# A per-image attention stage: the broadcast of w and the transpose of z done with VectorE's 32x32 block transposes

## The chip, the cores and the metric

The kernel runs on one core of a Trainium2 chip. The core's engines each work through their own instruction list and meet at semaphores: TensorE (PE, with its weight loads PEld), VectorE (DVE), ScalarE (ACT), GpSimd (POOL) and SyncE (SP), which issues all transfers here. The metric is the time of one execution on the device, in microseconds (us).

## What is computed

```python
def reference(x, W_qkv, b_qkv, W_proj, b_proj, codebook, bias):   # x: 16 x 256 x 32 x 32
    ...
    x = x + attention(_gn(x))      # _gn: group norm over 32 groups of 8 channels
    x = x + conv(_gn(x))           # 7 x 7 depthwise, weights looked up in a codebook
    return x

def attention(v):                  # 8 heads of 32 channels, n = 1024 positions
    p = W_qkv @ v + b_qkv          # q = k = v = p
    att = softmax(p_h @ p_h.T * n ** -0.5)      # 32 x 32 per head
    return W_proj @ (att @ p_h) + b_proj
```

The kernel never forms p. With the Gram matrix G of an image's normalised channels (256 x 256), the scores are W G W^T plus terms from the bias: with m the mean of a channel times W plus bias (called w), N w_d w_e is added per head. The rest of the attention collapses into one 256 x 256 matrix per image (nT), which is multiplied with the image (x1).

## The kernel before

The 16 images go through a first stage one after the other, software-pipelined over two images: step i does image i's scores (stage a) and the output products of image i-1 (stage b), and prepares image i+1. A second stage, the convolution, starts when all images are done; the change doesn't touch it. Steps 0 to 3 and 13 to 16 are written out, steps 4 to 12 run in a loop. Each engine's order is the order of the code in its own `step` function; there is no scheduler. Matrices of 256 rows are held as two halves of 128 partitions (CH = 2).

TensorE in a step: `columns` (L922, w from the mean, 12 tiny products), the Gram matrix in f16 (L940, two halves), `x1(0)` (L957, output products of image i-1, four pieces x1(0) to x1(3), each in two groups), four transposes of z (L981), the broadcast of w (L985: ones times a diagonal matrix, so that every partition gets the row w), x1(1), U = Gram x Wq^T (L992), half of x1(2), S = Wq U (L1002), the rest of x1(2), half of x1(3), transposes of image i+1 (L889, two of four), the rest of x1(3), the product with the softmax (L1016, "BT"), the other transposes, and the N products (L1025). The weights of f32 products are loaded twice, so 4 products show as 8.

VectorE in a step: w from the products (L725, L737), the statistics of image i+1 (L654), the low half of the Gram matrix (L749: z = half of the diagonal blocks plus the low part), group statistics of image i+1 (L640 to L625), `whole_gram` (L760: Gram = z + z^T, z^T from TensorE's transposes), the bias with the head mask (L782), the scale and shift of image i+1 (`image_norm`, L630 to L674), the mean cut into three bf16 parts (L645 to L649), the sums of squares of image i-2 (L685), then the softmax: the add of bias and S (L792), the maximum (L793, L794), and after ScalarE's exponentials the reciprocal and scaling (L796, L798). Behind them come the low parts of image i+1 (`split_lo`, L701), the weighted sum of w by the softmax (L809, gives aw), and nT (L821, L822).

ScalarE in a step: the diagonal of w (L539), copies of the Gram halves (L547), `copy_out(0)` (L521: a finished x1 to yT), w's broadcast row out of PSUM (L552), copy_out(1), U (L555), normalising image i+1 (`normalise`, L495, two halves), the exponentials (L561), `split_hi` (L501), copy_out(2) and (3), BT (L569), split_hi again, and the copy of aw (L574).

GpSimd, once copy_out(3) of an image is done, squares it (L424) and folds it in three halvings (L415), and takes the power -1/2 of the variance (L409) as soon as L625 has given it: `image_norm` waits for that. Image 0's squares stand ahead of GpSimd's loop, those of images 1 to 13 inside it. SyncE loads image i+3 when image i is normalised.

Of the kernel before, what the change touches and what calls it, by code (L numbers as in the profile page):

```python
# [37 lines left out]
P = 128  # L38
# [40 lines left out]
STAT_LINKS, PARTS_LINKS, MIX_LINKS, SOFT_LINKS, TABLE_LINKS = 11, 4, 1, 3, 9  # L79
# [40 lines left out]
def build(nc, x, wqT, wq, wpT, bq, bp, cbias, book, ident_d, mask_d, spread_d, edge_d, out):  # L120
    ctx = ExitStack()
    with ctx:
# [15 lines left out]
        ident, mask, ones = sb("ident", [P, P]), sb("mask", [P, P]), sb("ones", [P, P])  # L138
# [17 lines left out]
        z_sb, gram, u_sb, bt_sb = (halves(carve(CH * C)) for _ in range(4))  # L156
# [16 lines left out]
        w_bc = soft_room[:, 1, :]  # L173
        shifts = soft_room[:, :, :].rearrange("p u (c b) -> p u c b", b=B)
        diag = sb("diag", [P, CH, P])
# [75 lines left out]
        zt_done, gram_out, w_ready, w_out = sem("zt_done"), sem("gram_out"), sem("w_ready"), sem("w_out")  # L251
        cols_done, diag_ready, wbc_done, wbc_out = sem("cols_done"), sem("diag_ready"), sem("wbc_done"), sem("wbc_out")
# [49 lines left out]
        def _(sp):  # L302
# [185 lines left out]
        def _(act):  # L488
# [22 lines left out]
            def step(i, cycle, turn):  # L511
# [3 lines left out]

                def copy_out(j):
# [18 lines left out]
                def diagonal():  # L535

                    act.wait_ge(w_ready, i + 1)
                    for h in range(CH):
                        ins = nc.scalar.activation(diag[:, h, :], ident[:, :], ACT.Copy, scale=wcol[:, h:h + 1])  # L539
                    ins.then_inc(diag_ready, 1)  # L540

                if stage_b:
                    diagonal()
# [4 lines left out]
                if not stage_b:  # L548
                    diagonal()
# [23 lines left out]
                act.wait_ge(aw_ready, i + 1)  # L573
                nc.scalar.activation(aw_all[:, :, i], aw, ACT.Copy).then_inc(aw_kept, 1)  # L574
# [22 lines left out]
        def _(dve):  # L597
# [65 lines left out]
            def image_norm(i, turn):  # L663
# [10 lines left out]
                V.tensor_tensor(mu, mu0, back_t[:, 1, 0:CH], ALU.mult).then_inc(mu_ready, 1)  # L674
                dve.wait_ge(mu_ready, i + 1)
# [43 lines left out]
            def step(i, cycle, turn):  # L719
# [10 lines left out]
                if not stage_a:  # L730
                    V.scalar_tensor_tensor(beta[:, :, :], CW[:, 0:CH * B].rearrange("p (h b) -> p h b", h=CH), 1.0 / N,
                                           mean_bp[:, :, :], ALU.mult, ALU.add).then_inc(beta_ready, 1)
                if stage_a:
# [3 lines left out]
                    V.tensor_tensor(wcol, w0, bq_sb, ALU.add).then_inc(w_ready, 1)  # L737
                if only(i, B):
# [13 lines left out]

                if more and stage_b:
# [3 lines left out]
                def whole_gram():  # L757

                    dve.wait_ge(zt_done, i + 1)
                    V.tensor_tensor(gram, GB[:, :].rearrange("p (h c) -> p h c", h=CH), z_sb, ALU.add).then_inc(gram_out, 1)  # L760


# [6 lines left out]
                if only(i, 0):  # L769
                    whole_gram()  # L770
                elif stage_a:
# [3 lines left out]
                if stage_a and stage_b:  # L775
                    whole_gram()
                if stage_a:

                    dve.wait_ge(w_out, i + 1)
                    soft.start(i)  # L780
                    for h in range(CH):
# [5 lines left out]
                if not only(i, 0, 1, B):  # L787
                    sum_squares(i - 2)
                if stage_a:
                    dve.wait_ge(s_done, i + 1)  # L790
                    dve.wait_ge(wbc_out, i + 1)
                    soft.link(V.tensor_tensor(att, SN[:, 0:C].rearrange("p (h e) -> p h e", h=CH), diag[:, :, :], ALU.add))  # L792
# [6 lines left out]
                    ins.then_inc(att_ready, 1)  # L799
                if more:  # L800
                    split_lo(i + 1, 0)
                    split_lo(i + 1, 1)
                if stage_a:

                    dve.wait_ge(att_ready, i + 1)
                    if stage_b:
                        dve.wait_ge(aw_kept, i)
                    for h in range(CH):
# [303 lines left out]
```

## Time and profile before

| | before |
|---|---|
| median of 3 runs (lowest, highest) | 515.36 us (515.09, 515.41) |
| the profiled execution, its span | 515.29 us, 513.5 us |
| TensorE, its weight loads, busy | 491.5 us (96%), 431.8 us (84%) |
| VectorE, ScalarE, GpSimd busy | 419.9 us (82%), 325.3 us (63%), 204.6 us (40%) |
| chain that ended last | PE 87%, DVE 4%, ACT 2%, DMA 2% |
| granted TensorE clock | 0.998 |
| transfers | 41.89 MB, mean 82 GB/s |
| VectorE idle ahead of image 0's L630 | 1.30 us, ended by GpSimd's L409 |

The profile shows one execution. The first stage ends at about 310 us of the span. Lengths of matrix products are modelled ends: those of neighbouring groups overlap, so how long a group holds TensorE is read from one group's start to the next one's. Small VectorE and ScalarE instructions in a row also overlap by some tens of nanoseconds.

### The profile page before, as it was taken

Reading aid. Unit: us, or ns where it says so; the run is one execution under the profiler, and the core shown is the slowest. Engines: PE = TensorE matmul, PEld = TensorE weight load, DVE = VectorE, ACT = ScalarE, POOL = GpSimd, SP = SyncE. Lnnn points to the kernel's source line nnn. Section 1 sums busy time; section 2 is a strip of 40 time slices with the busy share of each in tenths; the row PEclk is TensorE's granted clock in tenths of the full one; section 3 lists DMA queues with packets and bytes.
Section 4 is the critical chain, followed back from the end, with each engine's and each line's share of the span. In section 5 each row is a group of like instructions: output and inputs, shape, how many; then the busy total and the mean of one; then the engine's idle time right before and its main releaser. Section 6 shows DMA issues by size and latency. Waiting matters only on the chain.

```text
span 513.5 us, 10846 instructions
## 1 busy us (share of the span) xinstructions
PE 491.5 (96%) x3498; PEld 431.8 (84%) x3498; DVE 419.9 (82%) x1132; ACT 325.3 (63%) x842; POOL 204.6 (40%) x113
## 2 busy tenths in 40 slices
PE   2899899999999999999999999999999999999995
PEld 2578678778877878878887778999999999999994
DVE  4876977877887787788778538599999999999995
ACT  1456267456556646745654736688888888878860
POOL 3101552553464265256336427624161433335220
PEclk9999999999999999999999999999999999999999
DMA  7732022022022102202000001125344371734336
GB/s 252 166 106 78 5 84 81 2 83 82 8 76 82 45 36 82 82 0 82 0 2 1 0 17 22 55 70 158 112 113 128 97 205 46 198 101 124 114 114 153
DMA packets 52805, 41.89 MB, mean 82 GB/s; under 512 B 12146, under 2 KB 46526, under 8 KB 52766
## 3 DMA queue, kind: packets, MB, share of 16 engines
q1 hardware_dynamic: 52780, 41.57, 28.1%
q8 instruction: 14, 0.23, 0.2%
q14 instruction: 11, 0.09, 0.1%
HBM read 24.63 MB, written 17.05 MB: 81 GB/s over the span
## 4 chain that ended last, share of the span: by engine, by line
PE 87%; DVE 4%; ACT 2%; DMA 2%; POOL 1%; issue 1%; SPq 1%; DVEq 0%; POOLq 0%
PE bank L957 20%; PE bank L1062 11%; PE bank L1064 10%; PE bank L1063 9%; PE bank L940 9%; PE bank L1025 6%; PE bank L889 5%; PE bank L992 5%; PE bank L1002 3%; PE bank L1016 3%; PE bank L902 2%; PE bank L981 1%; PE bank L985 1%; DVE yT L863 1%; ACT band L508 1%
## 5 line engine op out<-in xcount | busy, mean ns | idle before, releaser
L508 ACT ACTIVATE band<-bank,edge 128x192 f32<-128x192 f32 x488 | 153.7, 530 | 30.6 <-PE bank L1064 25.2
L468 POOL TENSOR_TENSOR yT<-yT,soft_room 128x2048 f32 (+3 forms) x20 | 66.4, 3327 | 103.8 <-DMA soft_room<-shift_rows 103.1
L1062 PE MATMUL bank<-yT,band 128*128 (+1 forms) x512 | 104.0, 285 | 0.2 <-DVE nt_room L861 0.2
L1064 PE MATMUL bank<-yT,band 128*128 (+1 forms) x512 | 99.0, 275 | 0.0
L424 POOL TENSOR_TENSOR band<-yT 128x2048 f32 (+1 forms) x14 | 50.4, 3600 | 116.3 <-ACT yT L521 116.3
L1063 PE MATMUL bank<-yT,band 128*128 (+1 forms) x512 | 95.6, 268 | 0.0
L957 PE MATMUL bank<-nt_room,band 128*128 128x256 f32 x352 | 84.6, 380 | 0.5 <-ACT yT L521 0.5
L863 DVE TENSOR_TENSOR yT<-yT,weights 128x512 f32 x64 | 82.5, 1290 | 0.0
L1062 PEld LDWEIGHTS bank<-yT,band 128*128 128x128 f32 x512 | 77.4, 191 | 1.9 <-issue 0.5
L1063 PEld LDWEIGHTS bank<-yT,band 128*128 128x128 f32 x512 | 77.8, 192 | 0.0
L1064 PEld LDWEIGHTS bank<-yT,band 128*128 128x128 f32 x512 | 77.8, 192 | 0.0
L957 PEld LDWEIGHTS bank<-nt_room,band 128*128 128x128 f32 x352 | 64.9, 190 | 9.0 <-ACT yT L521 0.9
L521 ACT ACTIVATE yT<-bank 128x512 f32 (+1 forms) x64 | 39.2, 646 | 42.7 <-PE bank L957 42.6
L415 POOL TENSOR_TENSOR band<-band 128x1024 f32<-128x1024 f32 (+2 forms) x42 | 57.0, 1357 | 3.3
L865 DVE TENSOR_TENSOR yT<-yT,nt_room 128x512 f32 x64 | 55.6, 870 | 2.2
L701 DVE SCALAR_TENSOR_TENSOR band<-bank,band 128x512 f16<-128x512 f32 x64 | 41.1, 685 | 15.2 <-ACT band L501 14.0
L940 PE MATMUL bank<-band 128*128 128x512 f16 (+1 forms) x256 | 51.7, 352 | 0.1
L861 DVE TENSOR_TENSOR nt_room<-bank,weights 128x512 f32<-128x512 f32 x64 | 43.8, 684 | 6.3 <-PE bank L1064 3.9
L940 PEld LDWEIGHTS bank<-band 128*128 128x128 f16 x256 | 23.4, 97 | 22.2 <-DVE band L701 1.8
L957 PE MATMUL bank<-nt_room,yT 128*128 128x256 f32 x160 | 38.5, 379 | 0.0
L501 ACT ACTIVATE band<-bank 128x512 f16<-128x512 f32 x64 | 34.6, 597 | 3.1 <-PE bank L889 3.1
L539 ACT ACTIVATE diag<-ident,columns_room 128x128 f32<-128x128 f32 x32 | 11.1, 394 | 37.0 <-DVE columns_room L737 37.0
(117 smaller groups left out, 726.5 us busy)
## 6 DMA issues: line engine op xcount, KB each, us to landing
out<-yT SPq DMA_DIRECT2D x15, 1024.0 KB, 5.7
yT<-in_x SPq DMA_DIRECT2D x10, 1024.0 KB, 5.4
band<-in_x SPq DMA_DIRECT2D x5, 1024.0 KB, 5.4
weights<-table_rows SPq DMA_DIRECT2D x16, 256.0 KB, 3.4
soft_room<-shift_rows SPq DMA_DIRECT2D x16, 128.0 KB, 6.0
band<-in_x SPq DMA_DIRECT2D x2, 512.0 KB, 4.5
out<-yT SPq DMA_DIRECT2D x2, 512.0 KB, 3.8
taps<-book_wide SPq DMA_DIRECT2D x12, 24.5 KB
```

What stands on the lines that cost most here:

```text
L415: ins = pool.tensor_tensor(sq[:, :, 0:half_rows], sq[:, :, 0:half_rows], sq[:, :, half_rows:2 * half_rows], ALU.add)
L424: pool.tensor_tensor(sq, own, own, ALU.mult).then_inc(squared, 1)
L468: return pool.tensor_tensor(own, own, shifts[:, u, chans, images].rearrange("p c b -> p b c").unsqueeze(3) .to_broadcast([P, images.stop - ...
L508: ins = nc.scalar.activation(dst, src, ACT.Copy, scale=keep)
L861: V.tensor_tensor(scaled[q % 2], CONV[q][:, :].rearrange("p (c b h) -> p b c h", b=B, h=HG), scale, ALU.mult)\
L863: V.tensor_tensor(own, own, shift, ALU.add).then_inc(add_link, 1)
L865: V.tensor_tensor(own, own, scaled[q % 2], ALU.add).then_inc(sum_ready, 1)
L940: ins = T.matmul(GRAM[h][:, h * P:2 * C], xcT[:, k, 0, h * P:(h + 1) * P], xcT[:, k, :, :].rearrange("p t c -> p (t c)")[:, h * P:2 * C], ...
L957: ins = T.matmul(X1[b][:, g * C:(g + 1) * C], xc[last][:, k, (2 * j + g) * P:(2 * j + g + 1) * P], nT[:, k, :], start=(k == 0), stop=(k == ...
L1062: T.matmul(dst[:, c, :, :], band[:, par, CB + ch, :], src, start=True, stop=False)
L1063: T.matmul(dst[:, c, :, 1:HG], band[:, par, 2 * CB + ch, :], src[:, :, 0:HG - 1], start=False, stop=False)
L1064: ins = T.matmul(dst[:, c, :, 0:HG - 1], band[:, par, ch, :], src[:, :, 1:HG], start=False, stop=True)
```

## The change

- The transpose of z goes: with Gram = z + z^T, U is made of z alone, S of that U, and VectorE adds the transpose of the scores, head by head, in the softmax (`flipped`, a block transpose of 128 x 256 and a second add). Both terms of the bias are symmetric, so half of it is added ahead of that.
- The broadcast of w through TensorE goes, with ScalarE's diagonal and its copy out of PSUM: VectorE's block transpose of the column w repeated 32 times (`w_rows`) gives each head's 32 partitions the row of w. The bias is then only written on the diagonal blocks, four instructions on 32 partitions each; the head mask is loaded into both halves of the tile `bias` once.
- The weighted sum of w by the softmax (`weigh_rows`) is four products of 32 partitions and one sum, and moves a step later: for image i-1 it stands ahead of image i's softmax, for the last image behind it. ScalarE's copy of aw moves with it, to just ahead of the exponentials.
- The mean's parts (`mean_parts`) move from ahead of the softmax to behind the maximum, while ScalarE takes the exponentials.
- On TensorE U follows x1(0), x1(1) is cut around S in place of x1(2); on ScalarE copy_out(1) moves behind U's copy, which puts it between U and normalising.

```diff
-            z_sb, gram, u_sb, bt_sb = (halves(carve(CH * C)) for _ in range(4))
+            z_sb, u_sb, bt_sb = (halves(carve(CH * C)) for _ in range(3))
+            flipped = carve(CH * C)[:, 0:CH * P]
...
-                             (mask[:, :], mask_d), (bq_sb, bq), (bp_sb, bp), (cb_sb, cbias),
+                             (bias[:, :, :], mask_d.unsqueeze(1).to_broadcast([P, CH, P])), (bq_sb, bq), (bp_sb, bp), (cb_sb, cbias),
...
@@ ScalarE, step
-                if stage_b:
-                    diagonal()
                 for h in range(CH):
                     act.wait_ge(gram_done, i * 2 + h + 1)
...
                 copy_out(0)
-                act.wait_ge(wbc_done, i + 1)
-                nc.scalar.activation(w_bc, CW[:, C:2 * C], ACT.Copy, scale=float(N)).then_inc(w_out, 1)
-                copy_out(1)
                 act.wait_ge(u_done, i + 1)
                 nc.scalar.activation(u_sb, UX[:, :].rearrange("p (h c) -> p h c", h=CH), ACT.Copy).then_inc(u_out, 1)
+                copy_out(1)
                 if more:
                     normalise(i + 1, nxt, 0)
                     normalise(i + 1, nxt, 1)
+                if stage_b:
+                    keep_aw(i - 1)
                 act.wait_ge(nmax_ready, i + 1)
...
@@ VectorE, step
+                    dve.wait_ge(w_ready, i + 1)
+                    V.transpose(w_rows[:, turn, :, :], wcol.unsqueeze(2).to_broadcast([P, CH, HEAD])).then_inc(rows_ready, 1)
...
-                if stage_a and stage_b:
-                    whole_gram()
                 if stage_a:
 
-                    dve.wait_ge(w_out, i + 1)
...
-                    for h in range(CH):
-                        ins = V.scalar_tensor_tensor(diag[:, h, :], w_bc[:, h * P:(h + 1) * P], wcol[:, h:h + 1],
-                                                     mask[:, :], ALU.mult, ALU.add)
-                    ins.then_inc(wbc_out, 1)
+                    dve.wait_ge(rows_ready, i + 1)
+                    for p0 in range(0, P, HEAD):
+                        own = slice(p0, p0 + HEAD)
+                        ins = V.scalar_tensor_tensor(bias[own, :, own], w_rows[own, turn, :, :], N / 2.0,
+                                                     wcol[own, :].unsqueeze(2).to_broadcast([HEAD, CH, HEAD]), ALU.mult, ALU.mult)
+                    ins.then_inc(bias_ready, 1)
                 if more:
                     image_norm(i + 1, nxt)
...
+                    if stage_b:
+                        weigh_rows(i - 1, (turn + 2) % 3)
+                    if not only(i, 0, 1):
+                        sum_squares(i - 2)
                     dve.wait_ge(s_done, i + 1)
...
+                    soft.link(V.tensor_tensor(att, SN[:, 0:C].rearrange("p (h e) -> p h e", h=CH), bias[:, :, :], ALU.add))
+                    soft.link(V.transpose(flipped, att.rearrange("p h e -> p (h e)")))
+                    soft.link(V.tensor_tensor(att, att, flipped.rearrange("p (h e) -> p h e", h=CH), ALU.add))
                     soft.link(V.tensor_reduce(smax, att, AX.X, ALU.max))
                     V.tensor_scalar(nmax, smax, -SCALE, None, ALU.mult).then_inc(nmax_ready, 1)
+                    if more:
+                        mean_parts(i + 1)
                     dve.wait_ge(exp_done, i * 2 + 2)
...
+                def weigh_rows(image, at):
...
+                    for p0 in range(0, P, HEAD):
+                        own = slice(p0, p0 + HEAD)
+                        ins = V.tensor_tensor(w_att[own, :, :], att[own, :, own], w_rows[own, at, :, :], ALU.mult)
...
+                    V.tensor_reduce(aw, w_att, AX.X, ALU.add).then_inc(aw_ready, 1)
...
@@ TensorE, step
                 pe.wait_ge(z_out, i * 2 + 2)
                 for m in range(CH):
                     for k in range(CH):
-                        ins = T.transpose(GB[:, m * C + k * P:m * C + (k + 1) * P], z_sb[:, k, m * P:(m + 1) * P], ident[:, :])
-                ins.then_inc(zt_done, 1)
-
-                pe.wait_ge(diag_ready, i + 1)
-                T.matmul(CW[:, C:2 * C], ones[:, :], diag[:, :, :].rearrange("p h c -> p (h c)"), start=True, stop=True)\
-                    .then_inc(wbc_done, 1)
-                x1(1)
...
+                        ins = T.matmul(UX[:, m * C:(m + 1) * C], z_sb[:, k, m * P:(m + 1) * P], wqT_sb[:, k, :],
                                        start=(k == 0), stop=(k == CH - 1))
                 ins.then_inc(u_done, 1)
-                x1(2, range(0, 1))
+                x1(1, range(0, 1))
...
                 ins.then_inc(s_done, 1)
-                x1(2, range(1, 2))
+                x1(1, range(1, 2))
+                x1(2)
                 x1(3, range(0, 1))
```

ScalarE in step 3, from the copies of the Gram halves to BT. Names are those of the tiles' rooms: `yT<-bank` is a copy_out, `soft_room<-bank` w's broadcast row, `band<-bank 128x512` U and later BT, the 128x1024 pair normalising. Before:

```order
L547 ACTIVATE band<-bank 128x256 x2
L521 ACTIVATE yT<-bank 128x256x2
L552 ACTIVATE soft_room<-bank 128x256
L521 ACTIVATE yT<-bank 128x256x2
L555 ACTIVATE band<-bank 128x512
L495 ACTIVATE band<-yT,columns_room 128x1024 x2
L561 ACTIVATE soft_room,columns_room<-soft_room,columns_room 128x128 x2
L501 ACTIVATE band<-bank 128x2x256 x2
L521 ACTIVATE yT<-bank 128x256x2 x2
L569 ACTIVATE band<-bank 128x512
```

With the change:

```order
L546 ACTIVATE band<-bank 128x256 x2
L529 ACTIVATE yT<-bank 128x256x2
L549 ACTIVATE band<-bank 128x512
L529 ACTIVATE yT<-bank 128x256x2
L498 ACTIVATE band<-yT,columns_room 128x1024 x2
L522 ACTIVATE aw_all<-columns_room 128x2
L558 ACTIVATE soft_room,columns_room<-soft_room,columns_room 128x128 x2
L504 ACTIVATE band<-bank 128x2x256 x2
L529 ACTIVATE yT<-bank 128x256x2 x2
L566 ACTIVATE band<-bank 128x512
```

The copy of w's row is gone, copy_out(1) stands behind U's copy and so right ahead of normalising, and the small copy of aw stands between normalising and the exponentials.

VectorE in step 3, from the last instruction of `image_norm` to behind the maximum; `columns_room` holds all small columns. Before:

```order
L674 TENSOR_TENSOR columns_room<-columns_room,back_t 128x2
L645 CAST columns_room<-columns_room 128x2
L646 TENSOR_TENSOR columns_room<-columns_room 128x2
L647 CAST columns_room<-columns_room 128x2
L648 TENSOR_TENSOR columns_room<-columns_room 128x2
L649 CAST columns_room<-columns_room 128x2
L685 TENSOR_REDUCE squares<-band 128x4x4 x2
L792 TENSOR_TENSOR soft_room<-bank,diag 128x256
L793 TENSOR_REDUCE columns_room<-soft_room 128x2
L794 TENSOR_SCALAR columns_room<-columns_room 128x2
L796 RECIPROCAL columns_room<-columns_room 128x2
```

With the change:

```order
L671 TENSOR_TENSOR columns_room<-columns_room,back_t 128x2
L761 TENSOR_TENSOR soft_room<-soft_room 32x64 x4
L764 TENSOR_REDUCE columns_room<-soft_room 128x2
L685 TENSOR_REDUCE squares<-band 128x4x4 x2
L798 TENSOR_TENSOR soft_room<-bank,bias 128x256
L799 STREAM_TRANSPOSE band<-soft_room 128x256
L800 TENSOR_TENSOR soft_room<-soft_room,band 128x256
L801 TENSOR_REDUCE columns_room<-soft_room 128x2
L802 TENSOR_SCALAR columns_room<-columns_room 128x2
L642 CAST columns_room<-columns_room 128x2
L643 TENSOR_TENSOR columns_room<-columns_room 128x2
L644 CAST columns_room<-columns_room 128x2
```

The five instructions of the mean's parts have left the place ahead of the sums of squares for the one behind the maximum; the weighing of the image before stands where they were, and a transpose and a second add stand between the add and the maximum.

## Rows read from the trace of the kernel before

**Rows 1.** TensorE's timeline: start us, length, engine, line, operation, tiles, count, [idle].

```profile
32.56 1.97 PE L1025 MATMUL bank<-band,weights 128*128 128x256 f32 x8
...
161.85 1.97 PE L1025 MATMUL bank<-band,weights 128*128 128x256 f32 x8
...
166.99 1.89 PE L957 MATMUL bank<-nt_room,band 128*128 128x256 f32 x8
168.72 0.60 PE L981 MATMUL bank<-ident,band 128*128 128x128 f32 x4
169.15 0.60 PE L985 MATMUL bank<-diag,ones 128*128 128x256 f32 x2
...
173.90 1.15 PE L1002 MATMUL bank<-band,weights 128*128 128x128 f32 x8
...
176.61 1.04 PE L889 MATMUL bank<-ident,band 128*128 128x128 f32 x8
...
180.09 1.97 PE L1025 MATMUL bank<-band,weights 128*128 128x256 f32 x8
...
289.50 1.97 PE L1025 MATMUL bank<-band,weights 128*128 128x256 f32 x8
```

**Rows 2.** ScalarE's timeline in the same image.

```profile
169.01 0.63 ACT L521 ACTIVATE yT<-bank 128x512 f32 x1 [1.44 <-PE bank L957]
...
173.73 2.36 ACT L495 ACTIVATE band<-band,columns_room 128x1024 f32<-128x1024 f32 x2
176.20 0.40 ACT L561 ACTIVATE soft_room<-soft_room,columns_room 128x128 f32<-128x128 f32 x1
...
177.25 1.08 ACT L501 ACTIVATE band<-bank 128x512 f16<-128x512 f32 x2 [0.17 <-PE bank L889]
178.22 1.17 ACT L521 ACTIVATE yT<-bank 128x512 f32 x2
```

**Rows 3.** VectorE's timeline in the same image.

```profile
164.97 0.16 DVE L737 TENSOR_TENSOR columns_room<-columns_room 128x2 f32<-128x2 f32 x1
...
167.83 0.28 DVE L749 SCALAR_TENSOR_TENSOR band<-bank,band 128x128 f32<-128x128 f32 x1
...
168.84 0.43 DVE L616 SCALAR_TENSOR_TENSOR dev<-columns_room,stat_t 128x32 f32<-128x32 f32 x1
...
170.66 0.60 DVE L782 SCALAR_TENSOR_TENSOR diag<-soft_room,columns_room,mask 128x128 f32<-128x128 f32 x2
171.28 0.18 DVE L630 TENSOR_SCALAR back<-columns_room 128x32 f32<-128x32 f32 x1
...
172.64 0.17 DVE L645 CAST columns_room<-columns_room 128x2 bf16<-128x2 f32 x1
...
173.55 0.68 DVE L685 TENSOR_REDUCE squares<-band 128x128 f32 x2
175.09 0.42 DVE L792 TENSOR_TENSOR soft_room<-bank,diag 128x256 f32<-128x256 f32 x1 [0.86 <-PE bank L1002]
```

**Rows 4.** GpSimd's timeline in the same image: folds of the squares, then the power.

```profile
165.01 4.22 POOL L415 TENSOR_TENSOR band<-band 128x1024 f32<-128x1024 f32 x3
170.22 1.02 POOL L409 TENSOR_TENSOR columns_room<-columns_room 128x4 f32<-128x4 f32 x1 [0.99 <-DVE columns_room L625]
```

**Rows 5.** Timelines of GpSimd and VectorE in image 2.

```profile
53.85 2.35 POOL L415 TENSOR_TENSOR band<-band 128x1024 f32<-128x1024 f32 x1
...
53.92 2.31 DVE L737 TENSOR_TENSOR columns_room<-columns_room 128x2 f32<-128x2 f32 x1
```

**Rows 6.** VectorE's timeline, steady image: a transpose of 64 columns.

```profile
168.34 0.25 DVE L621 STREAM_TRANSPOSE stat_t<-stat 128x64 f32<-128x64 f32 x1
```

**Rows 7.** VectorE's timeline in image 0.

```profile
21.05 0.68 DVE L654 BATCH_NORM_STATS2 bn<-yT 128x6 f32<-128x512 f32 x1
...
22.50 0.20 DVE L640 BATCH_NORM_AGGREGATE stat<-bn 128x2 f32<-128x12 f32 x1
```

**Rows 8.** TensorE's timeline in image 15.

```profile
305.50 1.13 PE L1016 MATMUL bank<-weights,soft_room 128*128 128x256 f32 x4 [0.21 <-DVE soft_room L798]
```

More of the change, by code:

```diff
@@ L137, in build @@
         taps = sb("taps", [PARTS * TAPS, SLOTS, C], BF16)
-        ident, mask, ones = sb("ident", [P, P]), sb("mask", [P, P]), sb("ones", [P, P])
+        ident, ones = sb("ident", [P, P]), sb("ones", [P, P])
         squares = sb("squares", [P, 4, C // CH // 32, CH, B])
@@ L172, in build @@
         att = halves(soft_room[:, 0, :])
-        w_bc = soft_room[:, 1, :]
+        w_rows = soft_room[:, 1, 0:3 * CH * HEAD].rearrange("p (t h e) -> p t h e", t=3, h=CH)
+        w_att = soft_room[:, 1, 3 * CH * HEAD:4 * CH * HEAD].rearrange("p (h e) -> p h e", h=CH)
         shifts = soft_room[:, :, :].rearrange("p u (c b) -> p u c b", b=B)
-        diag = sb("diag", [P, CH, P])
+        bias = sb("bias", [P, CH, P])
         bn = sb("bn", [P, CH, 2, 6])
@@ L514, in step, with keep_aw @@
                 nxt = (turn + 1) % 3
+                def keep_aw(image):
+                    act.wait_ge(aw_ready, image + 1)
+                    nc.scalar.activation(aw_all[:, :, image], aw, ACT.Copy).then_inc(aw_kept, 1)
                 def copy_out(j):
@@ L572, in step @@
                     split_hi(i + 1, 3)
-                act.wait_ge(aw_ready, i + 1)
-                nc.scalar.activation(aw_all[:, :, i], aw, ACT.Copy).then_inc(aw_kept, 1)
+                if only(i, B - 1):
+                    keep_aw(i)
                 if only(i, 3):
@@ L674, in image_norm, with mean_parts @@
                 V.tensor_tensor(mu, mu0, back_t[:, 1, 0:CH], ALU.mult).then_inc(mu_ready, 1)
+            def mean_parts(i):
                 dve.wait_ge(mu_ready, i + 1)
@@ L730, in step @@
                 if not stage_a:
-                    V.scalar_tensor_tensor(beta[:, :, :], CW[:, 0:CH * B].rearrange("p (h b) -> p h b", h=CH), 1.0 / N,
-                                           mean_bp[:, :, :], ALU.mult, ALU.add).then_inc(beta_ready, 1)
+                    V.tensor_tensor(beta[:, :, :], CW[:, 0:CH * B].rearrange("p (h b) -> p h b", h=CH), mean_bp[:, :, :],
+                                    ALU.add).then_inc(beta_ready, 1)
                 if stage_a:
@@ L751, in half_gram @@
                     ins.then_inc(z_out, 1)
+                def weigh_rows(image, at):
+                    if not only(image, 0):
+                        dve.wait_ge(aw_kept, image)
+                    for p0 in range(0, P, HEAD):
+                        own = slice(p0, p0 + HEAD)
+                        ins = V.tensor_tensor(w_att[own, :, :], att[own, :, own], w_rows[own, at, :, :], ALU.mult)
+                    ins.then_inc(w_att_ready, 1)
+                    dve.wait_ge(w_att_ready, image + 1)
+                    V.tensor_reduce(aw, w_att, AX.X, ALU.add).then_inc(aw_ready, 1)
                 if more and stage_b:
@@ L768, in step @@
                     ins = image_sums(nxt, QUARTERS[3:])
-                if only(i, 0):
-                    whole_gram()
-                elif stage_a:
+                if stage_a and stage_b:
                     half_gram(1)
@@ L799, in step @@
                     ins.then_inc(att_ready, 1)
+                    soft.end()
                 if more:
@@ L802, in step @@
                     split_lo(i + 1, 1)
-                if stage_a:
+                if only(i, B - 1):
                     dve.wait_ge(att_ready, i + 1)
-                    if stage_b:
-                        dve.wait_ge(aw_kept, i)
-                    for h in range(CH):
-                        ins = V.tensor_tensor_reduce(diag[:, h, :], att[:, h, :], w_bc[:, h * P:(h + 1) * P], 1.0, 0.0,
-                                                     ALU.mult, ALU.add, aw[:, h:h + 1])
-                    ins.then_inc(aw_ready, 1)
-                    soft.end()
+                    weigh_rows(i, turn)
                 if more:
@@ L832, in _ @@
             image_norm(0, 0)
+            mean_parts(0)
             weight_parts(V, Chain(dve, wq_link, 2 * (PARTS - 1)), wqT_parts, wqT_sb, wrest[0:2], wq_ready)
@@ L913, in columns @@
                     if stage_b:
-                        pe.wait_ge(wbc_out, i)
+                        pe.wait_ge(w_ready, i)
                     if stage_a:
```

29 lines of the change are left out of this document (6 added, 23 removed).

## The prediction, made before the change was run

> **What bounds the kernel now.** I read the page's busy shares first, then TensorE's timeline over one image of the first stage, then the other engines' timelines over the same stretch, taking the start of the N products (L1025) as the mark of an image. From 161.85 to 180.09, 18.24 us, TensorE issues one group after the other with no idle [rows 1]: it is the bound. From image 0's mark at 32.56 to image 14's at 289.50 there are 14 gaps, 256.94 us [rows 1]. Fourteen times 18.24 is 255.3; the other 1.65 us are one event, in image 2: L737, two numbers wide and normally 0.16 us, took 2.31, because GpSimd's L415 had begun 0.07 us earlier and L737 came out only as that 2.35 us piece ended [rows 5]. In the steady images L737 (164.97) slips in 0.04 us ahead of L415 (165.01) [rows 3, 4].
>
> The other engines are nearly as tight. VectorE stood idle 0.86 us before the softmax add L792 [rows 3]. ScalarE works almost without a wait from normalising (173.73) through exponentials, splits and copies, 0.17 us at 177.25 the longest [rows 2]. So removing TensorE work can gain little before another route is the bound; the question is which.
>
> **TensorE's own saving.** The four z transposes and the broadcast product run from 168.72 to 169.59 (0.43 to the second, and 0.60 less the 0.16 us by which a group's recorded end overlaps the next) [rows 1]: 0.87 us per image. Its floor is 17.37 us.
>
> **The ScalarE route.** x1(0) starts 5.14 us after the mark (166.99) [rows 1]. S started 6.91 us after that; without transposes (0.43), broadcast (0.44) and x1(1), one of the eight-pass groups of 1.73 us (166.99 to 168.72), it starts 4.31 us after it, at mark + 9.45. S itself is 1.15 − 0.16 = 0.99, so it ends at + 10.44. Now only the first half of x1(1) stands before S; its second half ends 0.87 later, at + 11.31. ScalarE's copy of a finished x1 starts 0.29 after it (169.01 against 168.72) and lasts 0.63 [rows 1, 2]: + 12.23. Before, normalising started as soon as U was copied; now it waits for this copy. It takes 2.36 us, begun 0.11 before its predecessor's recorded end (177.25 + 1.08 against 178.22 shows such an overlap): ends at + 14.48 [rows 2]. The moved 0.22 us copy of aw adds about 0.02 net beyond the overlaps: exponentials at + 14.50.
>
> TensorE reaches image i+1's transposes at + 11.31 + 1.73 + 0.87 = + 13.91, but they need that normalised image: they start at + 14.53 and TensorE idles 0.6 us. From there to the next mark took 176.61 to 180.09, 3.48 [rows 1], all of it TensorE work still there: next mark at **+ 18.01**. ScalarE agrees: from exponentials (176.20) to the end of copy_out(3) (178.22 + 1.16 = 179.38) took 3.18, less the 0.17 wait and 0.10 of overlap, so 2.91 [rows 2]; + 17.41, and after 0.6 of copying the next mark can follow at + 17.97.
>
> **The VectorE route.** Added at its start is the w transpose, as wide as L621, 0.25 us [rows 6], with its wait about 0.28. The half Gram ended at 168.11, mark + 6.26 [rows 3], so U's input is there at + 6.54 against U's turn at + 6.87: covered; without that cover it costs up to 0.28. L616 began at 168.84 and lasted until 169.27, while GpSimd's folds ended at 169.23 (165.01 + 4.22) [rows 3, 4]: it was held by them, and the 0.28 mostly falls into that; I take + 0.1. From there to L630 (171.28) nothing on VectorE counted but GpSimd's power (170.22 to 171.24) [rows 3, 4]; the removed Gram addition and L782 lay in its shadow, and the four quarter-width bias instructions go there. No row has their shape; 64 columns alone are 0.25 (L621) [rows 6], two 128-column L782 took 0.60 together [rows 3]; four cost 0.3 to 1.7 (four of L616's 0.43), I take 0.7, and up to 1.2 is hidden. mean_parts took 172.64 to 173.55, 0.91; it moves into the exponentials (some 0.9 long) [rows 2, 3], also hidden, at a risk of 0.1. The new weighing, four quarters and a 64-column sum, is 0.66 + 0.25 = 0.9 by the same rows: it exactly refills the place. The removed weighted sums at the end of the image lay beside splits waiting for ScalarE. So the add can start where it could before, 174.23 (175.09 − 0.86), plus at most 0.1: mark + 12.3 to + 12.5. S is there by then, so the idle 0.86 is used up. From add to exponentials was 1.11 (176.20) [rows 2, 3]; the new transpose of 256 columns and the second add come on top. The add's like is L792, 0.42 + 0.03 [rows 3]; for the transpose, 0.25 at 64 columns plus 192 at L792's rate is 0.45, bounds 0.25 to 0.7. Sum 2.0: exponentials at **+ 14.3 to + 14.5**, a tie with ScalarE's + 14.50. Every 0.1 us by which VectorE is later costs 14 x 0.1 = 1.4 us.
>
> **L737 and GpSimd.** The mark now follows copy_out(3) by 18.01 − 17.41 = 0.60, before by 0.71 (180.09 − 179.38); L737 keeps its 3.12 to the mark (164.97 − 161.85) [rows 1 to 3]. GpSimd's start hangs on copy_out(3). So L737 comes about 0.1 earlier against L415 than now: margin 0.14 instead of 0.04. Image 2's GpSimd work stands outside its loop and ran 0.1 earlier; there the margin would turn from − 0.07 to about + 0.03. I count the event as gone.
>
> **First and last image; constants.** In image 0 the Gram addition and the wait for the transposes vanish between L654's end (21.73) and L640 (22.50): the statistics of image 1 start at about 21.65 [rows 7], 0.85 earlier, and normalising, which waits on them, and with it the mark moves as much. In image 15, which has no successor, the 0.87 goes in full, and so does the wait for att_ready before L1016 (0.21 idle + 0.16 modelled end) [rows 8]: 1.24. The second stage follows it unchanged. The mask's load doubles by 64 KB; VectorE's wait for GpSimd's power at the start (1.30 idle, in the table) covers it, else 0.8 us at the table's mean 82 GB/s.
>
> **Sum**, against the profiled execution's 515.29 (0.07 under the median): − 0.85; 14 x 18.01 = 252.1 for 256.94, − 4.8; − 1.24. That gives 508.4.
>
> **Rivals.**
> - *VectorE becomes the bound* (0.17): a 0.7 us transpose, or slow quarters, exponentials 0.2 to 0.5 late, period 18.2 to 18.5: 511 to 515.3. For it: the tie. Against: its known rows only just reach the tie from above.
> - *L737 is caught in every image* (0.09), the slower side. If the next mark follows copy_out(3) by over 0.74 us, L737 comes behind L415's start and waits 2.15 us, with VectorE's idle no longer there to soak any of it up: 1.65 (as image 2 paid) to 2.1 per image, 531 to 538. Four caught images already give a loss. For it: image 2, and a present margin of 0.04. Against: the mark comes closer to copy_out(3). One to three caught images (0.05): 510 to 515.
> - *The bias quarters and GpSimd's power exclude each other* (0.06): the quarters read two operands from SBUF while the power runs, and L737 shows that such a pair can stand still for each other. Then three quarters wait until 171.24 and push L630 by about 0.5: exponentials 0.5 later than the tie, period 18.5, 515.29 − 0.85 + (14 x 18.5 − 256.94) − 1.24 = 515.3. Against it: L782 also reads two operands from SBUF and ran from 170.66 to 171.26 inside the power's 170.22 to 171.24, neither stretched [rows 3, 4]; only GpSimd's wide pieces held L737 and L616. The Trainium skill ("SBUF — State Buffer", Who interferes with whom) says that a VectorE instruction with two SBUF inputs and a GpSimd instruction that reads SBUF share a port as an exclusive lock, held for the whole instruction. L737 agrees with that, L782 beside the power does not.
> - *TensorE stays the bound* (0.05): normalising is early enough, 17.37 per image: 515.29 − 0.85 − 13.8 − 1.24 = 499.4.
> - *The change moves the order but the steady images stay at 18.24*: 515.29 − 0.85 − 1.65 − 1.24 = 511.5, inside the first rival.
>
> **How the numbers follow.** The forecast, 506 to 511, has 0.58. A difference under 0.2%, about 1 us, can't be told from none. Under 514.3 lie the forecast, TensorE's case, most of VectorE's (0.14) and some of the rest: 0.79 faster; 0.07 the same, VectorE's upper end and half of the power's; 0.14 slower, L737's case and what is left. The range 504 to 516.5 leaves out TensorE's case below and L737's above.
>
> **What would show it.** Right: marks 18.0 apart; TensorE idle about 0.6 before the transposes of the next image, released by ScalarE's normalising; no idle of VectorE before the softmax add; U without a wait; L737 at 0.16 to 0.25 throughout. VectorE's rival: ScalarE idle before the exponentials, released by the new maximum. L737's: 2.3 us on it in many images. Wrong altogether: marks at 17.4, or a wait for z before U.

## The result and the profile after

The changed kernel takes 512.50 us (512.23 to 513.24), the kernel before 515.38 beside it: a ratio of 0.9942, 95% interval 0.9930 to 0.9954. It is 2.9 us faster; 7.0 were forecast. The profiled execution is that of 512.23 us, its span 510.4. TensorE is busy for 480.5 us (before 491.5), VectorE for 435.3 (419.9), ScalarE for 305.2 (325.3), GpSimd for 204.8 (204.6).

TensorE's timeline after: the marks (now L1020) of images 0, 1, 2, 14 and 15, and a steady image from mark to mark; the rows that answer to [rows 1].

```profile
31.70 1.97 PE L1020 MATMUL bank<-band,weights 128*128 128x256 f32 x8
...
49.66 1.97 PE L1020 MATMUL bank<-band,weights 128*128 128x256 f32 x8
...
69.56 1.97 PE L1020 MATMUL bank<-band,weights 128*128 128x256 f32 x8
...
159.74 1.97 PE L1020 MATMUL bank<-band,weights 128*128 128x256 f32 x8
...
170.18 3.62 PE L962 MATMUL bank<-nt_room,band 128*128 128x256 f32 x16
174.26 1.09 PE L894 MATMUL bank<-ident,band 128*128 128x128 f32 x8 [0.47 <-ACT band L498]
175.19 1.03 PE L962 MATMUL bank<-nt_room,band 128*128 128x256 f32 x4
...
176.92 1.04 PE L894 MATMUL bank<-ident,band 128*128 128x128 f32 x8
177.79 1.97 PE L1020 MATMUL bank<-band,weights 128*128 128x256 f32 x8
...
285.95 1.97 PE L1020 MATMUL bank<-band,weights 128*128 128x256 f32 x8
...
302.42 1.99 PE L1020 MATMUL bank<-band,weights 128*128 128x256 f32 x8 [0.69 <-ACT band L566]
```

The reader is to see three things. A steady image takes 18.05 us (159.74 to 177.79) in place of 18.24. TensorE is no longer the bound: it waits 0.47 us ahead of the next image's transposes, for ScalarE's normalising (L498); read from the groups' starts, 16 products in 3.45 us from 170.18 on, it stands still for 0.63. And from 49.66 to 69.56, image 1 to 2, it is still 19.90 us, where the trace of before has 19.88 (50.80 to 70.68). Put together, in us of the two spans:

| stretch | before | after | change | forecast |
|---|---|---|---|---|
| up to image 0's mark | 32.56 | 31.70 | -0.86 | -0.85 |
| marks of image 0 to 14 | 256.94 | 254.25 | -2.69 | -4.8 |
| mark of image 14 to 15 | 17.82 | 16.47 | -1.35 | -1.24 |
| mark of image 15 to the first conv product (L1062, now L1057) | 13.03 | 14.19 | +1.16 | 0 |
| from there to the end of VectorE's last add | 188.86 | 189.48 | +0.62 | 0 |

Of the 3.8 us between forecast and profiled execution, 1.9 are image 2's event, 1.8 the last two lines, and about 0.2 is 13 steps of 18.03 in the mean for 18.01.

ScalarE's timeline in the same image [rows 2]:

```profile
171.33 0.64 ACT L529 ACTIVATE yT<-bank 128x512 f32 x1 [2.21 <-PE bank L962]
171.85 2.35 ACT L498 ACTIVATE band<-band,columns_room 128x1024 f32<-128x1024 f32 x2
...
174.20 0.39 ACT L558 ACTIVATE soft_room<-soft_room,columns_room 128x128 f32<-128x128 f32 x1
...
175.93 1.16 ACT L529 ACTIVATE yT<-bank 128x512 f32 x2
177.12 0.60 ACT L566 ACTIVATE band<-bank 128x512 f32<-128x512 f32 x1
```

copy_out(1) (171.33) waits for the second half of x1(1) and normalising follows it; it ends at 174.20, mark + 14.46, and the exponentials start there. copy_out(3) ends at 177.09; the copy of BT (L566), which the N products wait for, starts 0.03 behind that, and the next mark follows 0.07 behind its end: 0.70 behind copy_out(3).

VectorE's timeline in the same image [rows 3], with the new operations: bias quarters (L785), weighing (L761), the add and the block transpose (L798, L799).

```profile
167.95 0.90 DVE L785 SCALAR_TENSOR_TENSOR bias<-soft_room,columns_room 32x64 f32<-32x64 f32 x4
169.18 0.18 DVE L627 TENSOR_SCALAR back<-columns_room 128x32 f32<-128x32 f32 x1 [0.32 <-POOL columns_room L412]
...
170.41 0.90 DVE L761 TENSOR_TENSOR soft_room<-soft_room 32x64 f32<-32x64 f32 x4
...
172.06 0.42 DVE L798 TENSOR_TENSOR soft_room<-bank,bias 128x256 f32<-128x256 f32 x1
172.51 0.45 DVE L799 STREAM_TRANSPOSE band<-soft_room 128x256 f32<-128x256 f32 x1
...
173.91 0.17 DVE L802 TENSOR_SCALAR columns_room<-columns_room 128x2 f32<-128x2 f32 x1
...
180.91 0.16 DVE L737 TENSOR_TENSOR columns_room<-columns_room 128x2 f32<-128x2 f32 x1
```

GpSimd's timeline in the same image [rows 4]:

```profile
168.12 1.02 POOL L412 TENSOR_TENSOR columns_room<-columns_room 128x4 f32<-128x4 f32 x1 [1.01 <-DVE columns_room L622]
...
180.95 2.36 POOL L418 TENSOR_TENSOR band<-band 128x1024 f32<-128x1024 f32 x1
```

The maximum is ready at 174.08, 0.12 us ahead of the exponentials, so VectorE is as near to the bound as ScalarE. The quarters start 0.17 ahead of GpSimd's power and run beside it for 0.7 us at 0.22 each. L737 still slips in 0.04 ahead of L418 (180.91 against 180.95): the margin did not grow. Image 2, from the timelines of GpSimd, VectorE and TensorE [rows 5]:

```profile
52.71 4.21 POOL L418 TENSOR_TENSOR band<-band 128x1024 f32<-128x1024 f32 x3
52.78 2.31 DVE L737 TENSOR_TENSOR columns_room<-columns_room 128x2 f32<-128x2 f32 x1
...
58.36 1.99 PE L986 MATMUL bank<-weights,band 128*128 128x256 f32 x8 [1.67 <-DVE band L751]
```

L737 comes 0.07 us late, stands still for the whole of a GpSimd piece, and U waits for what is behind it. Behind image 15's mark come VectorE's `second_means` (group means and deviations) and the second stage; first the timelines of VectorE, GpSimd and TensorE in the kernel before:

```profile
310.95 1.18 DVE L616 SCALAR_TENSOR_TENSOR dev<-columns_room,stat_t 128x32 f32<-128x32 f32 x1
...
313.14 0.19 DVE L716 TENSOR_TENSOR shift_cols<-beta,back_t 128x32 f32<-128x32 f32 x1
...
313.52 1.04 POOL L461 TENSOR_TENSOR band<-yT 128x512 f32<-128x512 f32 x1 [1.44 <-ACT yT L521]
...
338.99 0.48 PE L1062 MATMUL bank<-yT,band 128*128 x2 [0.15 <-DVE nt_room L861]
```

After, from the same engines' timelines and GpSimd's, in order of time:

```profile
305.29 2.36 POOL L459 TENSOR_TENSOR band<-band 128x1024 f32<-128x1024 f32 x1
306.05 1.65 DVE L613 SCALAR_TENSOR_TENSOR dev<-columns_room,stat_t 128x32 f32<-128x32 f32 x1
...
308.62 1.04 POOL L464 TENSOR_TENSOR band<-yT 128x512 f32<-128x512 f32 x1 [0.97 <-ACT yT L529]
308.71 0.99 DVE L716 TENSOR_TENSOR shift_cols<-beta,back_t 128x32 f32<-128x32 f32 x1
...
309.73 5.28 DVE L695 TENSOR_SCALAR band<-bank,edge 128x192 f32<-128x192 f32 x16
...
315.07 0.34 PE L907 MATMUL bank<-taps,weights 96*128 96x192 bf16 x2 [0.99 <-DVE band L695]
...
329.77 4.08 POOL L471 TENSOR_TENSOR yT<-yT,soft_room 128x2048 f32 x1 [3.40 <-DMA soft_room<-shift_rows]
329.81 4.59 DVE L868 TENSOR_TENSOR yT<-yT,weights 128x512 f32 x1
...
335.88 0.48 PE L1057 MATMUL bank<-yT,band 128*128 x2 [0.78 <-DVE nt_room L866]
```

Two small VectorE instructions of `second_means`, each 0.2 us where nothing is in their way, end with GpSimd's work on the squares: L459, a fold of image 14's, at 307.65, and L464, squares of image 15's, at 309.66. Before, only L616 was held. VectorE comes to it 3.63 us behind image 15's mark in both kernels, but GpSimd's fold starts 2.87 behind the mark, 2.40 before (309.72 in the trace of before), so it holds VectorE 0.47 longer; and by that L716, which stood 0.38 ahead of GpSimd's next piece before (313.14 against 313.52), now comes 0.09 behind it. The bands (L695) start 7.31 behind the mark instead of 6.04, and TensorE waits 0.99 us for them. The second stage is TensorE's except at one place: VectorE's add L868 is held for a shift of 4.08 us, and TensorE waits 0.78 us for a bank, 0.15 before.

### The profile page after: what moved, and what is told of

Its sections match the earlier page's. It is cut to its first block, busy times and chain, and to the rows that moved or that the text cites. A ratio compares the mean times of both kernels' runs of the same rounds, so it can differ in the third digit from the quotient of the medians.

```text
span 510.4 us, 10690 instructions
## 1 busy us (share of the span) xinstructions
PE 480.5 (94%) x3402; PEld 418.6 (82%) x3402; DVE 435.3 (85%) x1212; ACT 305.2 (60%) x794; POOL 204.8 (40%) x113
## 4 chain that ended last, share of the span: by engine, by line
PE 52%; POOL 16%; ACT 13%; DVE 9%; issue 6%; DMA 2%; SPq 1%; POOLq 1%; DVEq 0%; ACTq 0%
PE bank L1057 11%; PE bank L1059 10%; PE bank L1058 10%; POOL band L427 6%; POOL band L418 6%; PE bank L962 6%; ACT band L498 5%; PE bank L945 3%; PE bank L1020 3%; ACT yT L498 2%; PE bank L894 2%; ACT yT L529 2%; POOL columns_room L412 2%; PE bank L986 2%; PE bank L907 2%
## 5 line engine op out<-in xcount | busy, mean ns | idle before, releaser
L1057 PE MATMUL bank<-yT,band 128*128 (+1 forms) x512 | 104.0, 285 | 0.8 <-DVE nt_room L866 0.8
L962 PE MATMUL bank<-nt_room,band 128*128 128x256 f32 x352 | 83.0, 380 | 0.5 <-ACT yT L529 0.5
L868 DVE TENSOR_TENSOR yT<-yT,weights 128x512 f32 x64 | 81.9, 1280 | 0.0
L1057 PEld LDWEIGHTS bank<-yT,band 128*128 128x128 f32 x512 | 77.5, 191 | 2.5 <-issue 1.2
L418 POOL TENSOR_TENSOR band<-band 128x1024 f32<-128x1024 f32 (+2 forms) x42 | 56.9, 1354 | 3.3
L546 ACT ACTIVATE band<-bank 128x256 f32<-128x256 f32 x32 | 12.3, 383 | 63.7 <-PE bank L945 63.7
```

The costliest lines, as they stand in the source:

```text
L418: ins = pool.tensor_tensor(sq[:, :, 0:half_rows], sq[:, :, 0:half_rows], sq[:, :, half_rows:2 * half_rows], ALU.add)
L868: V.tensor_tensor(own, own, shift, ALU.add).then_inc(add_link, 1)
L962: ins = T.matmul(X1[b][:, g * C:(g + 1) * C], xc[last][:, k, (2 * j + g) * P:(2 * j + g + 1) * P], nT[:, k, :], start=(k == 0), stop=(k == ...
L1057: T.matmul(dst[:, c, :, :], band[:, par, CB + ch, :], src, start=True, stop=False)
```

## The experiments

Each expectation says itself what its letters (A to F) stand for; they change from one to the next. The kernel before ran beside every group, at 515.39 and 515.42 us.

**1. Image 2's event.** The sum that L737 adds goes to PSUM instead of SBUF, so that L737 reads only one operand from SBUF.

```diff
-                    mix.link(small_sum(w0, 0))
+                    mix.link(small_sum(CW[:, C:C + CH], 0))
...
-                    V.tensor_tensor(wcol, w0, bq_sb, ALU.add).then_inc(w_ready, 1)
+                    V.tensor_tensor(wcol, CW[:, C:C + CH], bq_sb, ALU.add).then_inc(w_ready, 1)
```

> The changed kernel, with the sum w0 kept in PSUM, so that L737 (w = w0 + bias, two numbers wide) reads one operand from SBUF instead of two; nothing else differs. Theory A (image 2 still loses 1.9 us because L737 shares something with GpSimd's L418 that two SBUF operands need): L737 takes 0.16 to 0.2 us in every image, the gap between the marks of images 1 and 2 falls from 19.90 to about 18.0, and the time by 1.5 to 2.0 us, to about 510.6. Rival B (L737 is held by something else, say by the semaphore of the sum before it): L737 stays at 2.3 us in image 2 and the time at 512.5.

510.70 us (510.00 to 511.33), ratio 0.9906 [0.9889, 0.9922]. GpSimd and VectorE in image 2, from their timelines:

```profile
53.73 3.48 POOL L418 TENSOR_TENSOR band<-band 128x1024 f32<-128x1024 f32 x2
53.81 0.16 DVE L737 TENSOR_TENSOR columns_room<-bank,columns_room 128x2 f32<-128x2 f32 x1
```

L737 starts 0.08 behind the fold and runs beside it in 0.16 us, and image 1 to 2 takes 17.97 us (50.69 to 68.66). The median falls by 1.8 us, the gap by 1.93. L737 meets the fold as in the changed kernel, and nothing else was changed: the cause is the second operand in SBUF, and rival B is out.

**2. The same in the kernel before**, there at free columns of the same bank (`CW[:, 2 * CH * B:2 * CH * B + CH]`).

> The kernel before, with the sum w0 kept in PSUM as in the other run, nothing else. Theory A (the one long gap of the kernel before, 19.88 us, is L737 held by GpSimd's L415): that gap falls to 18.24 and the time by 1.65 us, to about 513.7. Rival B (something else): 515.4.

513.54 us, ratio 0.9965 [0.9951, 0.9979], 1.85 less than before; image 1 to 2 takes 18.24 us (50.78 to 69.02), as all others. So the forecast's reading of [rows 5] was right as to cause and price; that the change would remove it was not.

**3. ScalarE's order.** copy_out(1) is put behind normalising, so that normalising need not wait for it.

```diff
                 act.wait_ge(u_done, i + 1)
...
-                copy_out(1)
                 if more:
                     normalise(i + 1, nxt, 0)
                     normalise(i + 1, nxt, 1)
+                copy_out(1)
```

> The changed kernel, with copy_out(1) moved from ahead of normalising to behind it. Theory A (the steady image is bound by ScalarE's route: copy_out(1) waits for x1(1), normalising for the copy, TensorE's transposes for normalising): TensorE's 0.47 us idle before the transposes goes, the next limit is VectorE's maximum (mark + 14.34, 0.1 ahead of the exponentials now), marks 17.8 apart instead of 18.05; with the mark closer to copy_out(3), image 2's 2.3 us on L737 goes too: 507 to 510. Rival B (VectorE alone is already the bound): marks stay at 18.0, the idle only moves to another place, 512 to 512.5.

514.46 us, ratio 0.9984 [0.9975, 0.9994]: 2 us slower than the changed kernel, in steps of 18.17. ScalarE and TensorE in the step from the mark at 160.67, from their timelines:

```profile
173.73 0.61 ACT L529 ACTIVATE yT<-bank 128x512 f32 x1
174.40 1.13 PE L962 MATMUL bank<-nt_room,band 128*128 128x256 f32 x4 [0.54 <-ACT yT L529]
175.04 0.40 ACT L558 ACTIVATE soft_room<-soft_room,columns_room 128x128 f32<-128x128 f32 x1 [0.62 <-DVE columns_room L802]
```

Both ranges were missed. TensorE's wait for the transposes went, and two others took its place: x1(3) waits for the bank that copy_out(1) frees late, and the exponentials wait for VectorE's maximum, which comes at mark + 14.34 as it did in the changed kernel (174.84 + 0.17, and 173.91 + 0.17). Image 2's event stayed: the N products of image 1 start as far behind copy_out(3) as in the changed kernel (0.70), L737 takes 2.30 and the gap is 20.20 (49.69 to 69.89). So the wait of normalising for copy_out(1) was not all that set the step: VectorE's maximum left only 0.12 us to gain, and the late copy cost TensorE more than that.

**4. VectorE's cover.** The mean's parts go back from behind the maximum to `image_norm`, ahead of the softmax.

```diff
                 if more:
                     image_norm(i + 1, nxt)
+                    mean_parts_now(i + 1)
...
-                    if more:
-                        mean_parts(i + 1)
                     dve.wait_ge(exp_done, i * 2 + 2)
```

> The changed kernel, with the mean's parts put back to where they stood, ahead of the softmax, nothing else. Theory A (VectorE has only about 0.1 us to spare ahead of the exponentials): the 0.9 us lands in the period, marks about 18.8 apart, 522 to 525, slower than the kernel before. Rival B (VectorE has slack, ScalarE alone binds): marks stay at 18.05, 512 to 513.

523.66 us, ratio 1.0161 [1.0144, 1.0178], in steps of 18.95 (165.04 to 183.98). ScalarE's timeline in that step, then ScalarE, VectorE (L740 is L737 here) and GpSimd around image 1's end:

```profile
180.50 0.40 ACT L558 ACTIVATE soft_room<-soft_room,columns_room 128x128 f32<-128x128 f32 x1 [0.88 <-DVE columns_room L806]
```

```profile
49.84 1.14 ACT L529 ACTIVATE yT<-bank 128x512 f32<-128x512 f32 x2
...
54.71 0.16 DVE L740 TENSOR_TENSOR columns_room<-columns_room 128x2 f32<-128x2 f32 x1
54.74 4.22 POOL L418 TENSOR_TENSOR band<-band 128x1024 f32<-128x1024 f32 x3
```

The 0.9 us of five small instructions come back whole, 0.90 a step. Behind the maximum they are free; ahead of it there is no room for them. Without this part of the change the kernel would have been slower than before. The trace shows one thing more: here copy_out(3) ends 0.61 us ahead of the mark (50.98, 51.59; 0.60 in the later step, 164.44 and 165.04), L737 comes 0.03 ahead of the fold in image 2 and 0.14 in the later step (168.16 and 168.30), and the event is gone: image 1 to 2 takes 18.74.

**5. TensorE's hole.** Two products of ones and the identity, whose result nobody reads, between the first half of x1(3) and the transposes.

```diff
+                for _ in range(2):
+                    T.matmul(CW[:, C:C + P], ones[:, :], ident[:, :], start=True, stop=True)
                 if only(i, 0):
                     warm_up(WARM_UP[1])
```

> The changed kernel with two more 128x128 products on TensorE (some 0.43 us by the rate of its other fp32 products), between x1(2) and the exponentials' transposes, whose result nobody reads. Theory A and B (ScalarE's or VectorE's chain sets the step, and TensorE stands idle 0.47 us just there): they fall into the idle time, 512.3 to 513.0 us. Rival (TensorE's own work sets the step): 0.4 us an image for 15 images, 518 to 519 us.

512.03 us, ratio 0.9933 [0.9918, 0.9948], not slower than the changed kernel and 0.3 under the range expected. TensorE's timeline over one step:

```profile
159.83 1.97 PE L1022 MATMUL bank<-band,weights 128*128 128x256 f32 x8
...
173.72 0.61 PE L1003 MATMUL bank<-ident,ones 128*128 128x128 f32 x4
174.34 1.09 PE L894 MATMUL bank<-ident,band 128*128 128x128 f32 x8
...
177.88 1.97 PE L1022 MATMUL bank<-band,weights 128*128 128x256 f32 x8
```

18.05 us a step as without them. Half of TensorE's saving of 0.87 us an image, some 0.43, can be given back at no price in the steady images; this rules out that TensorE still sets the step. Image 15, which has no such wait, pays for them (16.91 from image 14's mark for 16.47); the second stage was 0.57 shorter in this execution (188.91), so the median does not show it.

**6. `second_means`.** The group sums, a copy of the deviations and a copy of beta are kept in PSUM, so that only the last of its instructions (table_cols, 0.18 us, beside no GpSimd work) still reads two operands from SBUF; the expectation says none.

```diff
-                group_means(table, grouped(stat_t[:, 0, :]))
+                mean = grouped(stat_t[:, 0, :])
+                table.link(V.tensor_reduce(gsum2, mean, AX.X, ALU.add))
+                V.scalar_tensor_tensor(dev[:, :, :], by_groups(gsum2), -1.0 / GROUP, mean, ALU.mult, ALU.add)
+                table.link(V.scalar_tensor_tensor(dev_too, by_groups(gsum2), -1.0 / GROUP, mean, ALU.mult, ALU.add))
+                table.link(V.tensor_tensor(dev2[:, :, :], dev_too, dev[:, :, :], ALU.mult))
...
-                V.tensor_tensor(shift_cols[:, :, :], beta[:, :, :], mean2, ALU.subtract).then_inc(shift_cols_ready, 1)
+                V.tensor_tensor(shift_cols[:, :, :], beta_too, mean2, ALU.subtract).then_inc(shift_cols_ready, 1)
```

> The changed kernel, with second_means' group sums, a second copy of the deviations and of beta in PSUM, so that no instruction of second_means reads two operands from SBUF. Theory C: L613 (1.65 us) and L716 (0.99) are held by GpSimd's squares of the last image (L459 to 307.65, L464 to 309.66), and that gives back about 1 us ahead of the second stage: both take 0.2, the bands begin some 1.8 us sooner, TensorE's wait of 0.99 ahead of L907 goes, the first conv product stands 13.2 us behind image 15's mark (14.19 now): 511.5 us, 511.1 to 511.8. Rival D: the bands are late for another reason (their 5.28 us of work, the last copies), the wait stays: 512.3 to 512.8.

511.24 us, ratio 0.9921 [0.9907, 0.9934]. VectorE's rows that answer to L613 and L716, one between them, and the bands:

```profile
305.89 0.19 DVE L715 SCALAR_TENSOR_TENSOR dev<-bank,stat_t 128x32 f32<-128x32 f32 x1
...
306.67 0.84 DVE L719 TENSOR_SCALAR columns_room<-columns_room 128x4 f32<-128x4 f32 x1
...
307.88 0.19 DVE L722 TENSOR_TENSOR shift_cols<-bank,back_t 128x32 f32<-128x32 f32 x1
...
308.08 5.29 DVE L697 TENSOR_SCALAR band<-bank,edge 128x192 f32<-128x192 f32 x16
```

From image 15's mark (302.24) to the bands it is now 5.84 us instead of 7.31, TensorE's wait is gone, and the first conv product stands 13.04 us behind the mark, 13.03 before the change. This line of the table is settled: `second_means` held by GpSimd, 1.15 us. A part of the hold moved to L719, which reads one operand.

**7. The second stage's shifts.** GpSimd's shifts take only 2 of the 8 values of each group and leave the rest out (the 16 in the expectation is a slip).

```diff
-                own = block_of(yT, turn * 2 + u)[:, images, chans, :]
+                own = block_of(yT, turn * 2 + u)[:, images, chans, 0:2]
```

> The changed kernel in which GpSimd's shifts of the second stage take 2 of the 16 values of each group (the rest of the shift is left out), so that a piece of 4.08 us becomes well under 1 us. Theory E: TensorE's one idle stretch in the second stage (0.78 us ahead of L1057 at 335.88; 0.15 before) is VectorE held 4.59 us by such a piece: it goes, 511.4 to 511.9 us. Rival F: it comes from the table rows' transfer (VectorE's first L866 waits 2.46 us for it): it stays at 0.5 to 0.8, 512.2 to 512.7 us.

511.20 us, ratio 0.9921 [0.9906, 0.9937], 0.2 under the range expected. From the first conv product to the end it takes 188.46 us instead of 189.48, and TensorE's idle stretch of 0.78 us is gone, so the pieces of GpSimd are its cause; the other 0.24 has no idle time of TensorE to belong to and stays open. VectorE's adds (L868) grouped by line, first in the changed kernel, then with the small shifts: count | busy, mean ns of one | idle ahead.

```profile
L868 DVE TENSOR_TENSOR yT<-yT,weights 128x512 f32 x64 | 81.9, 1280 | 0.0
```

```profile
L868 DVE TENSOR_TENSOR yT<-yT,weights 128x512 f32 x64 | 43.7, 683 | 0.0
```

38 us of VectorE's time were held by GpSimd in this stage, and all of it together was worth about 1 us, because TensorE sets its pace. How much falls on TensorE differs from one kernel to the next, with where the first shifts meet the adds: 0.15 us before, 0.78 after, 0.59 in experiment 6, none in experiment 5.

**8. Both mends,** experiments 1 and 6 in one kernel.

> The changed kernel with w's reduction in PSUM (as in the first experiment, 510.7) and second_means' operands in PSUM. Theory C: the two gains are in different places and add: 509.7 us, 509.3 to 510.1. Rival D: only the first one counts, 510.4 to 511.0.

508.98 us (508.74 to 509.86), ratio 0.9879 [0.9864, 0.9894], 6.4 us under the kernel before and 3.5 under the changed one. Steps of 18.05, 17.97 from image 1 to 2 (49.85 to 67.82), and 13.05 from image 15's mark to the first conv product (300.68 to 313.73). It is 1.7 less than experiment 1 and 0.3 less than the lower end of what was expected; in the two profiled executions 0.84 of the difference lies ahead of image 0's mark (32.73 and 31.89), where the two kernels do the same. This is the fastest version found, and within 0.6 us of the forecast, which had left both events out.

## Why the prediction was right and wrong

- **The bound changes hands: right.** TensorE stands still ahead of the transposes, released by normalising, 0.63 us by the groups' starts (0.6 forecast). U has no wait except in image 0 (0.80, the wait that the z transposes had there before) and image 2. The TensorE rival and VectorE's (no idle of ScalarE ahead of the exponentials in the steady images) did not come about; experiment 4 shows how near VectorE's was and experiment 5 how far TensorE's.
- **The step of 18.01: right, 18.05.** Its parts: exponentials at + 14.46 (14.50 forecast), transposes at + 14.52 (14.53), from there to the next mark 3.53 (3.48; the first group of transposes holds TensorE 0.93, 174.26 to 175.19, where a group took 0.88 before).
- **The tie of ScalarE and VectorE: right.** The maximum is ready at + 14.34, inside + 14.3 to + 14.5. The transpose took 0.45 (0.45 forecast), the four quarters 0.90 (0.7), weighing 1.07 (0.9, counted from 170.41 to the sums of squares at 171.48 in the trace). That the tie held in spite of the weighing has some luck in it: it could start 0.12 sooner against the mark than the mean's parts did (+ 10.67 for + 10.79), which nobody had counted. The dearer quarters stayed in the power's shadow: VectorE still waits 0.32 for it.
- **The quarters against GpSimd's power: rival rightly set low.** They ran beside it unstretched. Between the last two marks, against GpSimd's wide folds, which last to 293.32, the same four took 1.94 from 291.91 on: the rival's wait exists beside wide pieces, there without effect on the step.
- **"I count the event as gone": wrong, 1.9 us.** The step that failed is "The mark now follows copy_out(3) by 18.01 − 17.41 = 0.60, before by 0.71": it follows by 0.70, and by 0.70 before, as the row of 178.22 has 1.17 and not 1.16. The 0.60 was not read from a row but is the difference of two sums. copy_out(3) ended at + 17.35, 0.06 earlier than worked out, and the mark came 0.04 later; a margin of 0.1 is no larger than these two errors. The check by ScalarE's route did not catch it: 17.41 and 0.6 of copying are 18.01, not 17.97, and in the trace of before there are 0.03 us ahead of that copy (179.39 to 179.42) and 0.07 behind it (180.02 to 180.09), as there are now. What was worked out from the 0.60 is right: where the distance is 0.60 or 0.61, in experiment 4, the margins are the 0.14 and the + 0.03 of the forecast and the event is gone. Why the distance comes out at 0.70 in one kernel and 0.60 in the other is open. The event's own price and cause were right (experiments 1 and 2).
- **"The second stage follows it unchanged": wrong, 1.8 us.** It needed the same reading of GpSimd that had been given to L737. L616 stood already in the trace of before with 1.18 us in `second_means`; the change brought GpSimd's squares to another time against VectorE, one hold became longer and a second one came about: 1.16 (experiment 6). The 0.62 in the stage itself is the same kind of hold, at one place where it reaches TensorE (experiment 7).
- **First and last image: right in kind**, -0.86 for -0.85 and -1.35 for -1.24. Of the -0.86, 0.11 is luck of the start: TensorE's first transposes begin at 14.21 instead of 14.32, ahead of the operations that were changed, so about 0.75 is the change's. In experiments that leave image 0 as it is, its mark stands anywhere from 31.55 to 32.73.

The rule of the Trainium skill ("SBUF — State Buffer", Who interferes with whom) that the prediction weighed says that a VectorE instruction with two SBUF inputs contends with a GpSimd instruction that reads SBUF, through a shared port pair that is an exclusive lock. Of VectorE's two-port modes it says that whoever issues first has the pair for the whole instruction. The trace agrees for L737 (2.31 us for 0.16), L613 (1.65 for 0.19), L716 (0.99 for 0.19) and L868 (4.59 for 0.68) beside GpSimd's wide pieces, and does not for the quarters (0.22 each) beside the power of 128x4. The section also names VectorE's `tensor_scalar` among those that can take the shared pair; L719 in experiment 6, 0.84 us beside a fold that ended at 307.48, fits that.

## What to carry to other kernels

Where two engines stand still for each other, a margin of some hundredths of a microsecond is to be taken from a measured row that has both ends in it, not from the difference of two worked-out sums; and if the event costs 2 us, it is cheaper to take its cause away (one operand from PSUM) than to hope for the phase. A change that shifts one engine's start by a few microseconds shifts every later meeting with the others: go through the trace for instructions much longer than their like (1.18 where 0.19 is usual), and count each as a meeting that can get better or worse. Work moved off the engine that sets the pace pays only up to the next route, here 0.19 of 0.87 us an image.

## What was not expected of the hardware

- A VectorE instruction 4 numbers wide that reads one operand from SBUF was held 0.84 us beside a wide GpSimd fold (L719, experiment 6), while ones with two SBUF operands ran beside GpSimd's 1.02 us power at their usual 0.22.
- The first group of transposes behind the wait holds TensorE 0.93 us (174.26 to 175.19), the second, without a wait, 0.87 (176.92 to 177.79). It is 0.93 (174.34 to 175.27) in experiment 5 too, where the profile shows no idle; but the two products ahead of it, some 0.43 us from 173.72 on, leave about 0.2 there as well. Why that is was not tried.
- Taking 38 us of VectorE's held time out of the second stage shortened it by about 1 us (experiment 7).
